# Gathering queries on TensorE as 32 bit numbers, with the first one-hots ahead of the copy, in a graph attention kernel

## The edit

The three bf16 parts, and the operations that make them, are gone: TensorE multiplies a 32 bit one-hot directly with `qkv`. The one-hots have three fixed buffers: the first pair of a group uses buffer 0 or 1 by the group's parity, further pairs all use buffer 2, with a semaphore of their own (`far_used`). The first one-hot of group g + 2 is made before the copy of the queries of group g + 1, further ones after it.

```diff
-        q_parts = sb("q_parts", [P, NT, 3 * D], BF16)
+        late = sb("late", [P, NT * 3 * D], BF16)
...
+        hotT = late[:, 0:6 * GE].bitcast(F32).rearrange("p (b e) -> p b e", e=GE)
+        spare = late[:, 6 * GE:6 * GE + 3 * D]
...
-                for i in range(NU):
-                    tb = slice(UN * i, UN * i + UN)
-                    if l == 0:
-                        act.wait_ge(qkv_done, UN * i + UN)
-                    nc.scalar.activation(q_parts[:, tb, 0:D], qkv[:, tb, 0:D], ACT.Copy).then_inc(q_part[0], 1)
-                for i in range(NU):
-                    tb = slice(UN * i, UN * i + UN)
-                    act.wait_ge(q_rest, l * NU + i + 1)
-                    nc.scalar.activation(q_parts[:, tb, D:2 * D], acc[:, tb, 0:D], ACT.Copy).then_inc(q_part[1], 1)
...
-                def one_hots(word, d, r, n):
+                def one_hot(pr, shift, r, buf):
+
+                    t = tile_of(act, pr, shift)
+                    act.wait_ge(hotT_ready[l], pr + 1)
+                    nc.scalar.activation(dist[:, :], dst_rows[:, r, :], ACT.Abs, bias=neg_node[:, at(t)]).then_inc(dist_done[l], 1)
+                    act.wait_ge(dist_done[l], pr + 1)
+                    nc.scalar.activation(hotT[:, buf, :], dist[:, :], ACT.Relu, bias=1.0, scale=-1.0).then_inc(hotT_ready[l], 1)
+
+                def first_one_hot(word, d, r, n, half):
+
+                    act.wait_ge(rows_in[l][r], 16 * (n + 1))
+                    one_hot(word(d - 1)[0], word(d)[1], r, half)
+                    act.sem_inc(far_used[l], 1)
+
+                def further_one_hots(word, d, r):
 
                     a = word(d - 1)[0]
                     b, shift = word(d)
-                    act.wait_ge(rows_in[l][r], 16 * (n + 1))
-                    with act.Fori(a, b) as pr:
-                        t = tile_of(act, pr, shift)
-                        act.wait_ge(hotT_ready[l], pr + 1)
-                        nc.scalar.activation(dist[:, :], dst_rows[:, r, :], ACT.Abs, bias=neg_node[:, at(t)]).then_inc(dist_done[l], 1)
-                        act.wait_ge(dist_done[l], pr + 1)
-                        act.wait_ge(hotT_used[l], pr + 1)
-                        nc.scalar.activation(hotT[:, bass.ds(pr % 2, 1), :], dist[:, :], ACT.Relu, bias=1.0, scale=-1.0).then_inc(hotT_ready[l], 1)
+                    with act.If(b > a + 1):
+                        with act.Fori(a + 1, b) as pr:
+                            act.wait_ge(far_used[l], pr + 2)
+                            one_hot(pr, shift, r, 2)
...
+                    if not isinstance(g, int) or g + 2 < NG:
+                        first_one_hot(word, d + 2, r, n, u % 2)
                     if not isinstance(g, int) or g + 1 < NG:
                         copy_q(g + 1, word(d + 1)[0])
                     if not isinstance(g, int) or g + 2 < NG:
-                        one_hots(word, d + 2, r, n)
...
-                    nc.vector.tensor_tensor(rest(tb), qkv[:, tb, 0:D], q_parts[:, tb, 0:D], ALU.subtract).then_inc(q_rest, 1)
...
-                    nc.vector.tensor_tensor(q_parts[:, tb, 2 * D:3 * D], rest(tb), q_parts[:, tb, D:2 * D], ALU.subtract).then_inc(q_part[2], 1)
...
                         for c in range(chunks_of(g)):
-                            for k in range(3):
-
-                                last = MM(qd[:, c * P:(c + 1) * P], hotT[:, bass.ds(pr % 2, 1), c * P:(c + 1) * P],
-                                          q_parts[:, at(t), k * D:(k + 1) * D], start=first and c % 4 == 0 and k == 0,
-                                          stop=True, skip_group_check=True)
-                        last.then_inc(hotT_used[l], 1)
-                    gather_pair(a, True)
+                            last = MM(qd[:, c * P:(c + 1) * P], hotT[:, buf, c * P:(c + 1) * P], qkv[:, at(t), 0:D],
+                                      start=buf < 2 and c % 4 == 0, stop=True, skip_group_check=True)
+                        last.then_inc(hotT_used[l] if buf < 2 else far_used[l], 1)
+                    gather_pair(a, u % 2)
```

More of the change, by code:

```diff
@@ L113, in gnn_program @@
         dist = sb("dist", [P, GE], BF16)
-        hotT = sb("hotT", [P, 2, GE], BF16)
         hot = sb("hot", [P, 2, GC, P])
@@ L189, in gnn_program @@
         low = prod[0:1, 700:700 + NG]
-        qf = q_parts[:, :, :].rearrange("p t d -> p (t d)")
         def carve(at, *shape):
@@ L194, in carve @@
             sizes = {f"d{k}": n for k, n in enumerate(shape)}
-            return qf[:, at:at + math.prod(shape)].rearrange(f"p ({names}) -> p {names}", **sizes)
+            return late[:, at:at + math.prod(shape)].rearrange(f"p ({names}) -> p {names}", **sizes)
         hot_lo = [carve(i * LO * HB, HB, LO) for i in range(HOTS)]
@@ L202, in gnn_program @@
         src_lo = count_bufs[2].bitcast(BF16).rearrange("p (c two) -> p c two", two=2)
-        src_hi = hotT[:, :, :].rearrange("p b e -> p (b e)")[:, 0:2 * EC].rearrange("p (c two) -> p c two", two=2)
+        src_hi = count_bufs[0].bitcast(BF16).rearrange("p (c two) -> p c two", two=2)
         src_ci = prod[:, 0:EC].bitcast(I32)
@@ L284, in gnn_program @@
         layer_done = sem("layer_done")
-        q_part = sems("q_part", 3)
-        q_rest = sem("q_rest")
+        far_used = sems("far_used")
         self_prod = sem("self_prod")
@@ L673, in _ @@
                     act.wait_ge(layer_done, l)
-                for i in range(NU):
-                    tb = slice(UN * i, UN * i + UN)
-                    if l == 0:
-                        act.wait_ge(qkv_done, UN * i + UN)
-                    nc.scalar.activation(q_parts[:, tb, 0:D], qkv[:, tb, 0:D], ACT.Copy).then_inc(q_part[0], 1)
-                for i in range(NU):
-                    tb = slice(UN * i, UN * i + UN)
-                    act.wait_ge(q_rest, l * NU + i + 1)
-                    nc.scalar.activation(q_parts[:, tb, D:2 * D], acc[:, tb, 0:D], ACT.Copy).then_inc(q_part[1], 1)
-                    if l == 0 and i < 2:
-                        (fold_cols, fold_scaled)[i](1)
-                act.sem_inc(hotT_used[l], 2)
+                else:
+                    act.wait_ge(qkv_done, NT)
+                    fold_cols(1)
+                    fold_scaled(1)
+                act.sem_inc(far_used[l], 2)
                 act.sem_inc(hotT_ready[l], 1)
@@ L689, in _ @@
                     act.wait_ge(tab_ready, 1)
-                def one_hots(word, d, r, n):
+                def one_hot(pr, shift, r, buf):
[9 more added lines that the diff above has]
+                def further_one_hots(word, d, r):
                     a = word(d - 1)[0]
                     b, shift = word(d)
-                    act.wait_ge(rows_in[l][r], 16 * (n + 1))
-                    with act.Fori(a, b) as pr:
-                        t = tile_of(act, pr, shift)
-                        act.wait_ge(hotT_ready[l], pr + 1)
-                        nc.scalar.activation(dist[:, :], dst_rows[:, r, :], ACT.Abs, bias=neg_node[:, at(t)]).then_inc(dist_done[l], 1)
-                        act.wait_ge(dist_done[l], pr + 1)
-                        act.wait_ge(hotT_used[l], pr + 1)
-                        nc.scalar.activation(hotT[:, bass.ds(pr % 2, 1), :], dist[:, :], ACT.Relu, bias=1.0, scale=-1.0).then_inc(hotT_ready[l], 1)
+                    with act.If(b > a + 1):
+                        with act.Fori(a + 1, b) as pr:
+                            act.wait_ge(far_used[l], pr + 2)
+                            one_hot(pr, shift, r, 2)
                 def copy_q(g, b):
-                    act.wait_ge(hotT_used[l], b + 2)
+                    act.wait_ge(hotT_used[l], g + 1)
+                    act.wait_ge(far_used[l], b + 2 if isinstance(g, int) and g == NG - 1 else b + 3)
                     full = chunks_of(g) * P
@@ L720, in _ @@
                 word = pair_words(act, 0)
-                one_hots(word, 0, 0, 0)
+                first_one_hot(word, 0, 0, 0, 0)
+                further_one_hots(word, 0, 0)
                 if l == 0:
                     fold_kept(1)
+                first_one_hot(word, 1, 1, 0, 1)
                 copy_q(0, word(0)[0])
-                one_hots(word, 1, 1, 0)
+                further_one_hots(word, 1, 1)
                 def edge_group(word, d, g, u, r, n, slot=None):
@@ L748, in edge_group @@
                     if not isinstance(g, int) or g + 2 < NG:
-                        one_hots(word, d + 2, r, n)
-                for g in range(TURN):
-                    edge_group(word, g, g, g, (g + 2) % ROWS, (g + 2) // ROWS)
-                with act.Fori(1, 2 * FIRST_SLOT // TURN) as i:
+                        further_one_hots(word, d + 2, r)
+                with act.Fori(0, 2 * FIRST_SLOT // TURN) as i:
                     word = pair_words(act, TURN * i)
@@ L946, in blocks @@
                     return dve.Fori(0, NU)
-                def rest(tb):
-                    return acc[:, tb, 0:D]
                 with blocks() as i:
@@ L957, in _ @@
```

(28 more changed lines are left out.)

## The program it belongs to

```python
for l in range(L):                       # L = 2, H = 8 heads of 16
    xn = layernorm(x); pos = xn @ Wpos + bpos + deg * Wdeg + bdeg; xp = xn + pos
    q, k, v = (xp @ W + b for W, b in ((Wq, bq), (Wk, bk), (Wv, bv)))
    att = clip(einsum('ehd,ehd->eh', q[dst], k[src]) / 4, -50, 50)
    alpha = softmax of att over the edges of each dst
    x = x + segment_sum(v[src] * alpha, dst) @ Wo + bo
    x = x + gelu(layernorm(x) @ W1 + b1) @ W2 + b2
out = layernorm(x_in + x)
```

## The kernel as it stood

| | before |
|---|---|
| median of 3 runs | 2179.31 us |
| profiled execution, its time / its span | 2171.51 us / 2169.1 us |
| GpSimd (POOL) busy | 1555.0 us, 72% |
| VectorE (DVE) busy | 1449.7 us, 67% |
| TensorE (PE) busy | 1426.6 us, 66% |
| ScalarE (ACT) busy | 1098.2 us, 51% |
| one sum of a pair at its fastest in the timeline: 16 records, 32 bit, 128x136 | 2.09 us |
| mean granted TensorE clock | 0.837 |

### One profiled run, no edit

How to read it: one execution, slowest core, us unless ns; L and a number is a source line. 1 busy time by engine, 2 the same in 40 slices (tenths; PEclk the granted TensorE clock), 3 DMA queues, 4 the chain that set the end, 5 groups by cost and what they waited for, 6 DMA issues and landing times.

```text
span 2169.1 us, 44520 instructions
## 1 busy us (share of the span) xinstructions
PE 1426.6 (66%) x11693; PEld 1279.3 (59%) x11694; DVE 1449.7 (67%) x2484; ACT 1098.2 (51%) x1814; POOL 1555.0 (72%) x1584
## 2 busy tenths in 40 slices
PE   6757666666766777776455665666767677776655
PEld 5556555566656666665445665655656566666554
DVE  9977665666666766776557666655676666767655
ACT  4255444345666656664335444343555565665533
POOL 0377777777777777777747777777777777777774
PEclk9889788779998998888778788787888987888877
DMA  3355555555454545555524545544555545554553
GB/s 85 129 156 161 153 160 152 152 159 157 146 155 147 155 149 161 160 152 171 148 90 147 161 150 155 156 151 150 154 151 152 154 147 152 157 156 150 165 153 102
DMA packets 120301, 322.97 MB, mean 149 GB/s; under 512 B 31459, under 2 KB 43684, under 8 KB 120170
## 3 DMA queue, kind: packets, MB, share of 16 engines
q0 software_dynamic: 75072, 205.10, 32.1%
q1 hardware_dynamic: 44292, 115.07, 16.8%
q10 hardware_dynamic: 838, 1.60, 0.3%
HBM read 313.45 MB, written 9.73 MB: 149 GB/s over the span
## 4 chain that ended last, share of the span: by engine, by line
POOL 36%; issue 21%; DVE 16%; PE 12%; DVEq 7%; ACT 5%; DMA 2%; ACTq 1%; POOLq 0%; SPq 0%
POOL kv L563 36%; PE ps L1363 6%; DVE dots L1092 4%; DVEq L390 3%; PE ps L1345 3%; DVE prod L1082 3%; DVEq L356 2%; DMA kv<-kv_tab,src_idx 2%; DVE q_parts L845 2%; ACT prod L708 1%; PE ps L1316 1%; DVE acc L993 1%; DVE spot L1023 1%; ACT L669 1%; DVE not_nan L1094 1%
## 5 line engine op out<-in xcount | busy, mean ns | idle before, releaser
L563 POOL DMA_INDIRECT kv<-kv_tab,src_idx x1564 | 1551.2, 992 | 591.4 <-issue 467.8
L1363 PE MATMUL ps<-msg,hot 128*128 128x136 f32 x3896 | 707.2, 352 | 500.3 <-DVE acc L993 499.0
L1363 PEld LDWEIGHTS ps<-msg,hot 128*128 128x128 f32 x3896 | 654.7, 253 | 541.3 <-DVE msg L1114 275.2
L1345 PE MATMUL ps<-q_parts,hotT 128*128 x5844 | 438.5, 235 | 143.5 <-ACT hotT L702 78.6
L1345 PEld LDWEIGHTS ps<-q_parts,hotT 128*128 x5844 | 397.0, 106 | 195.5 <-issue 176.5
L1082 DVE TENSOR_TENSOR prod<-kv,prod 128x1024 f32<-128x1024 f32 (+1 forms) x198 | 239.7, 1211 | 273.3 <-DMA kv<-kv_tab,src_idx 182.5
L714 ACT ACTIVATE msg<-att 128x64 f32<-128x64 f32 (+1 forms) x198 | 50.5, 255 | 675.4 <-DVE att L1097 675.2
L998 DVE SCALAR_TENSOR_TENSOR hot<-dst_col,neg_base,ps 128x1024 f32<-128x1024 f32 (+1 forms) x246 | 311.8, 1267 | 102.4 <-issue 99.6
L1114 DVE TENSOR_TENSOR msg<-kv,ps 128x1024 f32<-128x1024 f32 (+1 forms) x198 | 238.8, 1206 | 95.1 <-issue 58.2
L699 ACT ACTIVATE dist<-dst_rows,neg_node 128x1024 bf16<-128x1024 int32 x246 | 281.5, 1144 | 21.2 <-ACT hotT L702 13.9
L702 ACT ACTIVATE hotT<-dist 128x1024 bf16 x246 | 259.9, 1057 | 43.4 <-ACT dist L699 43.3
(11 more groups left out here) (216 smaller groups left out, 946.4 us busy)
## 6 DMA issues: line engine op xcount, KB each, us to landing
dst_rows<-in_dst SPq DMA_DIRECT2D x194, 512.0 KB
kv<-kv_tab,src_idx POOLq DMA_INDIRECT x1564
kv_tab<-qkv SPq DMA_DIRECT2D x25, 128.0 KB
kv_tab<-qkv SPq DMA_DIRECT2D x3, 768.0 KB, 3.8
out_tab<-z SPq DMA_DIRECT2D x24, 64.0 KB
out<-out_tab SPq DMA_DIRECT2D x1, 1498.5 KB, 7.3
hot<-in_L_gnn_W SPq DMA_DIRECT2D x2, 256.0 KB
w<-in_L_gnn_W SPq DMA_DIRECT2D x2, 256.0 KB
```

The lines of the kernel that those rows point to most:

```text
L563: pool.indirect_dma_start(kv[:, u, c, :], None, kv_tab[l][:, :], bass.IndirectOffsetOnAxis(ap=src_idx[:, c, at(g)], axis=0)).then_inc(kv_i ...
L1345: last = MM(qd[:, c * P:(c + 1) * P], hotT[:, bass.ds(pr % 2, 1), c * P:(c + 1) * P], q_parts[:, at(t), k * D:(k + 1) * D], start=first an ...
L1363: last = MM(agg, hot[:, u % 2, c, :], msg[:, u % 2, c, :], start=(c == 0), stop=(c == nch - 1))
```

## Expected

The prediction took GpSimd's back-to-back gathers as the bound. ScalarE's new order would cost at most 62 us, over half absorbed, leaving 16 us net after counting 2 us gained from preparation: 2193 us, between 2163 and 2225.

## On the chip

Run time went up by 2.2%.

The changed kernel takes 2223.4 us (median of 8 runs, 2220.0 to 2227.2) where the kernel before takes 2176.3 us beside it: a ratio of 1.0217, 95% interval 1.0202 to 1.0232, or 47 us slower. The forecast was 2193 us.

What follows compares the result with a forecast made beforehand.

Steps and rivals of the forecast that it cites:

- What bounds the kernel: Where the change acts, GpSimd's 1564 gathers run back to back, 20.7 us per two groups; it waited for TensorE only 18.9 us.
- TensorE gets dearer by 0.2 to 0.3 us per pair: On TensorE, the 32 bit product comes near 2.09 us per pair, against 1.78 us for the three bf16 parts.
- The order costs 1.3 us for each turn of two groups in the middle stage: On ScalarE, a 2.3 us one-hot goes ahead of the copy of queries, about 1.0 us hidden, leaving +1.3 us.
- The 1.0 us taken off: In the gelu group, a vanishing wait for the projection hides about 1.0 us of the 2.3 us one-hot.
- The buffers and the turns with room absorb over half of it; I expect 16 us net: Over 24 turns in each of two layers, at most 62 us of added order cost shrinks to 16 us net.
- its room, 1.4 us in each turn: In the middle stage, two groups took 19.3 us against GpSimd's 20.7 us, so 1.4 us was to spare.
- the upper bound of 62 us: Largest loss from the order on ScalarE: 48 turns over two layers at 1.3 us each.
- The preparation is worth 2 us: Dropping 20 preparing operations per layer on ScalarE and VectorE gains 2 us, as they lie beside a gathering GpSimd.
- The way to the other side: Early one-hot lets TensorE gather at once; nearly all 18.9 us of GpSimd's waits go: 2163 us; faster by over 0.5%, chance 0.2.
- a small repayment on TensorE: On TensorE, fewer instructions and fixed addresses partly repay the 0.2 to 0.3 us more per pair.

## Afterwards

### Why the prediction had the direction and a third of the size

The measured outcome is 47 us slower, 2223.4 against 2176.3 us. Its main cause is the place of one operation in ScalarE's queue: in the 48 groups in which ScalarE also does the gelu and two table loads, the one-hot for two groups later now goes ahead of the copy of queries that VectorE is waiting for. With the one-hot put back behind the copy in those 48 groups alone, the kernel takes 2155.6 us; with it ahead in those alone, 2223.4 us, all of the loss. Two amounts are added up in the 47 us: the order costs 63 us against a kernel that differs in the order alone (2223.4 against 2160.1 us), and the rest of the change gives 16 us (2160.1 against 2175.9 us).

- **What bounds the kernel** (GpSimd's gathers back to back; it can only lose what it waits): right. GpSimd's wait for TensorE's sums rose from 18.9 to 68.2 us, 49.3 of the 51.5 us by which the span grew. Between the change and the kernel with the order put back the wait differs by 62.4 us and the time by 63 us. Over all eight kernels, whose times differ by up to 78 us, the span less this wait stays between 2145 and 2158 us; what makes those 13 us is open.

- **TensorE gets dearer by 0.2 to 0.3 us per pair**: right in sign, a little small in size, and not what costs the time. A pair costs 527.6 / 246 = 2.14 us, 0.36 us more. Yet with the 32 bit product kept and only the order undone the kernel takes 2160.1 us, less than before; and with the early one-hot beside the bf16 parts it takes 2233.2 us, so the loss is there without the 32 bit product.

- **The order costs 1.3 us for each turn of two groups in the middle stage**: right in direction, and the size agrees with the mean partly by luck. The mean turn went from 21.4 to 22.7 us, but turn by turn the growth lies between 0.1 and 3.1 us. The one-hot's 2.3 us did go ahead of the copy, and VectorE's wait for the copy in the gelu group went from 1.58 to 3.71 us. The 1.0 us taken off, for a wait for the projection that vanishes, was read from one turn and is missing in the next one of the kernel before:

```profile
956.92 0.29 DVE L1030 TENSOR_TENSOR x<-x,ps 128x128 f32<-128x128 f32 x1 [1.06 <-PE ps L1307]
...
975.04 0.28 DVE L1030 TENSOR_TENSOR x_odd<-x,ps 128x128 f32<-128x128 f32 x1
```

This wait stands in 4 of the 23 turns of layer one, 4.0 us in all. Against the kernel that differs in the order alone, whose mean turn is 21.0 us, the order costs 1.7 us for each turn.

- **"The buffers and the turns with room absorb over half of it; I expect 16 us net"**: this is the step that failed. The forecast took its room, 1.4 us in each turn, from one turn of 19.3 us, in which each group touched one tile, against GpSimd's 20.7 us. Of the 23 turns of the kernel before only eight took 18.4 to 19.6 us, the other fifteen 20.6 to 25.6. In the first fourteen the mean was 22.0 us, and GpSimd waited there 10.0 us for slots: on average there was no room. Only the last nine, with a mean of 20.3 us and no such wait, had some, 0.4 us each; in the changed kernel they take 21.9 us and GpSimd waits 8.2 us in them. In layer one 23 x 1.35 = 31 us of longer turns became 21.1 us of added waiting, in layer two 32 us became 28.2. Of the upper bound of 62 us that the forecast itself had worked out, 49 us came through as waiting against the kernel before. Against the kernel that differs in the order alone the turns grew by 79 us over both layers and the time by 63 us: a fifth was absorbed, not over half.

- **The preparation is worth 2 us**, as it lies beside a GpSimd that is already gathering: nothing contradicts it, but no run measures it alone. The wait of GpSimd in the first groups of layer one fell from 2.2 to 1.5 us in the change. A kernel with the old order that kept the preparation beside the 32 bit product, and let ScalarE wait for it before its first one-hot, took 2169.9 us where the one without took 2160.1 us, and GpSimd waited 7.9 us there; with the bf16 parts in use and no such wait of ScalarE it waited 0.9 us. So most of the 7.9 us belongs to the added wait.

- **The way to the other side** (TensorE gathers at once, nearly all of the 18.9 us go): it came true for the wait it named and not for the end. ScalarE's wait for the gathered queries fell from 51.3 to 2.3 us. But the same copy then left ScalarE later, because of what had been put ahead of it. Most of the 18.9 us did go in a kernel that kept the old order: 2160.1 us, 5.8 us of waits. Half of that gain came with the fixed buffers of one-hots and a first pair outside the loop: alone they gave 2168.1 us, with 4.0 us of waits. The forecast counted these as a small repayment on TensorE and gave them no share of GpSimd's waits. The other half came with the 32 bit product and the end of the preparation together.

What stays open: whether the 32 bit product or the missing preparation gives the second 8 us, and which part of the fixed buffers brings the 8 us, the addresses that no longer depend on a register, or ScalarE's and TensorE's shorter loops. The idle time of TensorE ahead of the hidden product of the gelu that the trace puts down to nothing but issue was 38.5 us before and 25.4 us with the fixed buffers alone; this fits, but no run took one part without the other.

### What to carry to other kernels

On an engine that works in order, an operation for later goes behind the one that another engine is waiting for, even where its own consumer would be glad of it earlier: here 2.2 us of one-hot in 48 places cost 63 us against the same kernel with the old order. Where an engine idles while its result is being used, that is the place for such work; moved ahead, it leaves the idle time empty and adds to the chain. And whether a stage has room is read from all of its turns, not from one turn in the timeline, and from where in it the bounding engine already waits. The mean turn alone doesn't tell it: with the order put back it was 21.0 us, also above GpSimd's 20.7 for its gathers, and GpSimd didn't wait for TensorE in that stage at all.

### What the runs showed of the hardware that was not expected

- **Three bf16 products and one 32 bit product of 128x128x128 are near each other, but not equal.** In the timelines 24 bf16 products of a pair took 1.50 us at their fastest and 1.73 us in many other pairs, 62.5 and 72 ns each; 8 products in 32 bit took 1.95 us at their fastest and 2.05 us in many others, 244 and 256 ns each. That is a ratio of 3.9 between the fastest and 3.6 between the others. The Trainium skill (FP8 and Floating Point Precision, TensorE Precision Notes) has true FP32 as four passes through the array; the recorded ratio is near it and a little lower.

- **A table load of ScalarE costs its 1.28 us and nothing more here.** In the timeline after, a load starts at 992.31 us and ends at 992.31 + 1.28 = 993.59, and the gelu starts at 993.60; the next load ends at 996.37 and the next operation starts at 996.39. Ahead of the loads ScalarE is idle for 1.8 us in all 102 of them together. The Trainium skill (ScalarE: Activation LUTs, What ACT_TABLE_LOAD costs) gives about 1283 ns for the load, which this trace matches, and about 1380 ns of draining on top for each switch, which it doesn't: the measurement decides.

- **Idle before an operation can be issue, and goes with fewer or simpler instructions elsewhere.** TensorE's hidden product for the gelu, which the change doesn't touch, had 38.5 us of such idle time before and 3.4 us after. With the fixed buffers alone it was 25.4 us, with the 32 bit product beside them 5.8 us.
